# Eight head products of a linear-attention kernel spread two, one, one and four over the four tiles of a sequence, with LayerNorm a sequence and a half ahead

## The chip, the cores and the metric

One core of a Trainium2 chip runs the kernel in one launch. The engines are TensorE (PE, with its weight loads as PEld), VectorE (DVE), ScalarE (ACT), GpSimd (POOL) and SyncE (SP, which issues every DMA here); each works through its own queue in order and waits on semaphores. The metric is device time in microseconds (us), a median of runs. The explanation uses one profiled execution, in which every instruction has a start and a duration.

## What is computed

For x of 16 sequences × 512 rows × 128, all float32:

```python
xn = layernorm(x)                                     # over the last axis
q, k, v = xn @ Wq.T, xn @ Wk.T, xn @ Wv.T             # 8 heads of 128
g = sigmoid(xn @ Wg.T + bg)                           # one gate per row and head
q, k = rms_norm(q) * qk_gain, rms_norm(k)
# in chunks of 64 rows, per head:
y_in    = softmax(mask(q @ k.T / sqrt(128))) @ v      # inside the chunk
y_cross = q @ state                                   # state of the chunks before
state   = state * prod(g) + k.T @ v
s = (y_in + y_cross) @ Wo.T
xr, xk = mu * xn + (1 - mu) * shifted(xn)             # one mu each
f = sigmoid(xr @ W_r.T) * (relu(xk @ W_k.T)**2 @ W_v.T)
out = x + s * silu(f)
```

## The kernel before

Work goes sequence by sequence (s = 0 to 15), and in a sequence by four tiles of 128 rows (j = 0 to 3, two chunks each). The setup folds weights: Wq and Wk of a head into one 128×128 matrix `a`, Wv and Wo into one. So instead of q and k the kernel makes, per head, `p_raw` = a · xT over the whole sequence (a **P product**, eight per sequence), scores are p_q · xT, and v already carries Wo. Projections of q and k are made only for their row norms.

- **A product** (`product`, L425) is three float32r matmuls of 512 columns (high·high, high·low, low·high) into one of two banks, PJ0 and PJ1. Product n waits until the product two before it has been read (`proj_read`, counted in order). Per tile and for the tile after it there are six projections: 0 to 3, which ScalarE squares and sums (`squares`), and 4 and 5, v, which ScalarE copies (`vp`). Each P product is copied by ScalarE into `p_raw`.
- **A tile on PE**: projections 0 and 1 for the next tile; the **turn** (L460: eight transposes of the last tile's softmax `att`); projection 2; `attend` (L472: att · v of the last tile); projection 3; the **scores** (L573), which wait for VectorE's `p_q`; then, by tile, `r_stage` and `k_stage` (j = 0), the transposes of the next sequence's xn (j = 1, into a bank of the increments), P products (j = 2 and 3, four each), `cross`, the two v projections, `increment`. `v_stage` of the feed-forward stands in tile 1, `z_stage` (gate inputs of the next sequence) in tile 2 and `gate_stage` (L401) at its end.
- **A tile on VectorE**: `p_q` = p_raw × factors (L968; the factors of the row norms come back by DMA, spread over the partitions); work that varies by tile; then `own` (four instructions, L997 and L998, which read the scores), mask, row maximum, subtraction, ScalarE's exp, sum, reciprocal, `att`; then the state update from the increments. `log_g` (L862, the input of `gate_stage`) stands in tile 2 behind the subtraction. GpSimd makes the other half of `att` (L1147) as soon as the reciprocal is there; the turn waits for both halves.
- **LayerNorm** of sequence s+1: statistics and shift on VectorE in tile 0 ahead of `own`; `norm_stage` (two small ScalarE instructions, logarithm and exponential) between the squares of projections 2 and 3 of tile 0; `xn_stage` ahead of the exp of tile 0; the transposes in tile 1; `xT_lo` on VectorE in tile 2.
- The order is written out by hand; nothing is planned at run time. SyncE's queue per sequence: factors of tile 1 out and in, x of sequence s+2, out of s-1, residual, factors of the other tiles.

## Time and profile before

| | |
|---|---|
| median of 3 runs (lowest, highest) | 970.99 us (969.94, 971.60) |
| profiled execution, and its span from first to last instruction | 971.35 us, 969.6 us |
| busy: PE / VectorE / ScalarE / GpSimd | 95% / 89% / 76% / 62% of the span |
| mean granted TensorE clock | 0.996 of full speed |

The profiled execution's time is 1.75 us more than its span (launch and end). Busy shares are means over the span; matmuls overlap, so PE's share is no measure of what it could still take on. In the rows below a line begins with start and duration in us; "x8" is the number of instructions merged; a bracket at its end is the idle time of the engine before it and who ended it.

### The profile page before, as it was taken

Reading aid. Unit: us, or ns where it says so; the run is one execution under the profiler, and the core shown is the slowest. Engines: PE = TensorE matmul, PEld = TensorE weight load, DVE = VectorE, ACT = ScalarE, POOL = GpSimd, SP = SyncE. Lnnn points to the kernel's source line nnn. Section 1 sums busy time; section 2 is a strip of 40 time slices with the busy share of each in tenths; the row PEclk is TensorE's granted clock in tenths of the full one; section 3 lists DMA queues with packets and bytes.
Section 4 is the critical chain, followed back from the end, with each engine's and each line's share of the span. In section 5 each row is a group of like instructions: output and inputs, shape, how many; then the busy total and the mean of one; then the engine's idle time right before and its main releaser. Section 6 shows DMA issues by size and latency. Waiting matters only on the chain.

```text
span 969.6 us, 17944 instructions
## 1 busy us (share of the span) xinstructions
PE 916.9 (95%) x5820; PEld 777.4 (80%) x5820; DVE 863.8 (89%) x1378; ACT 741.1 (76%) x3105; POOL 602.6 (62%) x511
## 2 busy tenths in 40 slices
PE   6899999999999999999999999999999999999996
PEld 5588787888888788787887888888887887878885
DVE  5798998989989898998989989899898989989896
ACT  5777878788787877778788787887878778787771
POOL 1485666757567485665757567485674856567583
PEclk9999999999999999999999999999999999999998
DMA  4212313213222222313213222122313213122131
GB/s 117 101 54 88 121 45 121 89 45 121 88 78 88 89 77 88 114 53 110 98 46 120 67 98 88 64 102 88 109 56 110 75 69 121 48 107 88 45 110 55
DMA packets 41004, 83.67 MB, mean 86 GB/s; under 512 B 3528, under 2 KB 32592, under 8 KB 32720
## 3 DMA queue, kind: packets, MB, share of 16 engines
q1 hardware_dynamic: 40912, 82.53, 24.1%
q8 instruction: 47, 0.77, 0.3%
q14 instruction: 45, 0.37, 0.1%
HBM read 77.80 MB, written 4.72 MB: 85 GB/s over the span
## 4 chain that ended last, share of the span: by engine, by line
PE 55%; DVE 27%; ACT 11%; issue 4%; POOL 2%; DMA 1%; POOLq 0%; ACTq 0%; DVEq 0%
PE PJ L429 25%; PE OUT L472 9%; PE SC L573 7%; PE OUT L480 6%; DVE r_sig L871 5%; PE SC L460 5%; ACT vp L715 3%; POOL att L1147 2%; ACT xn L631 2%; DVE p_q L968 2%; DVE own L1010 2%; DVE total L1017 2%; DVE woT L920 2%; ACT wqk_in L701 2%; DVE own L998 1%
## 5 line engine op out<-in xcount | busy, mean ns | idle before, releaser
L701 ACT ACTIVATE wqk_in<-PJ 128x128 f32<-128x128 f32 x1008 | 266.1, 293 | 13.4 <-PE PJ L429 11.9
L701 ACT ACTIVATION_READ_ACCUMULATOR wqk_in<-PJ 128x1 f32 x1008 | 225.8, 225 | 0.0
L1147 POOL TENSOR_TENSOR att<-own,inv_total 64x512 f32<-64x512 f32 x64 | 94.9, 1483 | 184.6 <-DVE inv_total L1019 184.6
L429 PE MATMUL PJ<-w_hi,xT_hi 128*128 128x512 f32 x384 | 180.2, 469 | 13.9 <-ACT vp L715 12.9
L429 PE MATMUL PJ<-w_lo,xT_hi 128*128 128x512 f32 x384 | 151.7, 395 | 0.0
L429 PE MATMUL PJ<-w_hi,xT_lo 128*128 128x512 f32 x384 | 151.6, 395 | 0.0
L1114 POOL TENSOR_TENSOR wo_in<-p_q,q_decay 128x512 f32<-128x512 f32 x96 | 123.2, 1301 | 32.7 <-DVE p_q L968 32.7
L1125 POOL TENSOR_TENSOR v_lo<-wv_in,v_hi 128x512 fp32r<-128x512 f32 x96 | 123.5, 1307 | 18.8 <-ACT v_hi L653 18.8
L1104 POOL TENSOR_TENSOR wv_in<-vp,v_scale 128x512 f32<-128x512 f32 x96 | 125.3, 1324 | 11.1 <-ACT vp L715 7.4
L968 DVE TENSOR_TENSOR p_q<-p_raw,factors 128x512 f32<-128x512 f32 x128 | 117.7, 960 | 15.9 <-DMA factors<-factors_hbm 13.0
L472 PEld LDWEIGHTS OUT<-vp,attT 128*128 128x128 f32 x1024 | 125.2, 193 | 6.6 <-DVE sg L1052 1.2
L573 PEld LDWEIGHTS SC<-xT,p_q 128*128 128x128 f32 x1024 | 124.9, 193 | 6.4
L472 PE MATMUL OUT<-vp,attT 128*128 128x128 f32 x1024 | 126.0, 277 | 0.9 <-DVE sg L1052 0.9
L573 PE MATMUL SC<-xT,p_q 128*128 128x128 f32 x1024 | 125.2, 276 | 0.0
L429 PEld LDWEIGHTS PJ<-w_hi,xT_hi 128*128 128x128 f32 x384 | 72.6, 189 | 47.3 <-ACT vp L715 19.1
L696 ACT ACTIVATE p_raw<-PJ 128x512 f32<-128x512 f32 x124 | 73.8, 596 | 46.8 <-PE PJ L429 44.8
L1137 POOL TENSOR_TENSOR woT<-woT,decay 128x512 f32<-128x512 f32 x64 | 80.0, 1272 | 45.9 <-PE OUT L480 45.9
L480 PEld LDWEIGHTS OUT<-woT,wo_in 128*128 128x128 f32 x768 | 97.7, 191 | 5.6
L480 PE MATMUL OUT<-woT,wo_in 128*128 128x128 f32 x768 | 100.1, 275 | 0.0
L715 ACT ACTIVATE vp<-PJ 128x512 f32<-128x512 f32 x128 | 73.8, 590 | 32.7 <-PE PJ L429 32.3
L746 ACT ACTIVATE attT<-SC 128x512 f32<-128x512 f32 x126 | 68.5, 596 | 38.5 <-PE SC L460 38.5
L429 PEld LDWEIGHTS PJ<-w_hi,xT_lo 128*128 128x128 f32 x384 | 72.2, 188 | 17.0
(155 smaller groups left out, 1934.8 us busy)
## 6 DMA issues: line engine op xcount, KB each, us to landing
factors<-factors_hbm SPq DMA_DIRECT2D x64, 1024.0 KB, 4.6
xs<-in_x SPq DMA_DIRECT2D x16, 256.0 KB, 4.8
y<-in_x SPq DMA_DIRECT2D x16, 256.0 KB, 2.8
out<-y SPq DMA_DIRECT2D x15, 256.0 KB, 2.3
factors_hbm<-factorsT SPq DMA_DIRECT2D x64, 8.0 KB, 1.3
wqk_in<-in_Wq SPq DMA_DIRECT2D x1, 512.0 KB, 4.5
wqk_in<-in_Wk SPq DMA_DIRECT2D x1, 512.0 KB, 4.4
wo_in<-in_Wo SPq DMA_DIRECT2D x1, 512.0 KB, 5.0
```

Source lines behind the costliest of these rows:

```text
L429: last = pe.matmul(pb[:, :], lhsT, rhs, start=(i == 0), stop=(i == len(hi_lo_pairs) - 1))
L472: last = pe.matmul(OUT[:, j * D:(j + 1) * D], attT[j % 2][:, h, :], vp[j % 2][:, h * D:(h + 1) * D], start=(j == 0 and h == 0), stop=(h == ...
L480: last = pe.matmul(OUT[:, j * D:(j + 1) * D], p_dec[:, h, :], state[:, h, :], start=(h == 0), stop=False)
L573: last = pe.matmul(SC[:, h * P:(h + 1) * P], p_q[j % 2][:, h, :], xT[par][:, 1 + j * P:1 + (j + 1) * P], start=(j not in PE_MASKS), stop=( ...
L701: last = act.activation(dst[:, k * HB + i, 0:D], PJ[k % 2][:, i * D:(i + 1) * D], ACT.Square, accum_out=ssq[b][:, k * HB + i:k * HB + i + 1])
L715: act.activation(vp[b][:, i * BANK:(i + 1) * BANK], PJ[i][:, :], ACT.Copy).then_inc(proj_read, 1)
L968: dve.tensor_tensor(p_q[b][:, hs, :], p_raw[par][:, hs, j * P:(j + 1) * P], factors[b][:, hs, :], ALU.mult).then_inc(pq_ready, 1)
L1104: pool.tensor_tensor(v_scaled[:, cs].rearrange("p (h d) -> p h d", h=HB), vp[b][:, cs].rearrange("p (h d) -> p h d", h=HB), v_scale[:, hs] ...
L1114: pool.tensor_tensor(p_dec[:, hs, :].rearrange("p h (a t) -> p (h a) t", a=2), p_q[b][:, hs, :].rearrange("p h (a t) -> p (h a) t", a=2), ...
L1125: pool.tensor_tensor(v_lo[:, cs], v_scaled[:, cs], v_hi[:, cs].bitcast(F32), ALU.subtract)\
L1137: pool.tensor_tensor(state[:, hs, :], state[:, hs, :], decay[par][:, 0, j, hs].rearrange("p (h o) -> p h o", o=1) .broadcast_to([P, HB, D] ...
L1147: pool.tensor_tensor(att[b][CH:P, :, CH:P], own[b][CH:P, :, :], inv_total[b][CH:P, :].rearrange("p (h o) -> p h o", o=1) .broadcast_to([CH ...
```

## The change

- **P products**: two in tile 0 (heads 0 and 1), one in tile 1 (head 2), one in tile 2 (head 3), four in tile 3. The product numbers are laid out anew, and the bank follows the product's number.
- **LayerNorm one sequence earlier**: the statistics of sequence s+2 stand at the end of VectorE's tile 0, behind the second state update; `norm_stage` is the first of ScalarE's tile 1; the shift in VectorE's tile 1; `xn_stage` in ScalarE's tile 2; the transposes behind the scores of tile 3, into the bank MI; `xT_lo` at the end of VectorE's tile 3, from MI instead of SBUF. Sequence 1 gets all this ahead of the loop.
- **The residual add** `y` goes from VectorE to GpSimd, behind `v_lo` of tile 0. **ScalarE** in tile 0 takes P and v ahead of `k_stage`. **PE** runs `gate_stage` ahead of the last increment. **SyncE** loads x of s+2 ahead of the factors of tile 1.

```diff
+        P_HEADS = ((0, 1), (2,), (3,), (4, 5, 6, 7))
+        P_JOBS = ((4, 6), (4,), (4,), (4, 5, 8, 9))
+        V_JOBS = ((5, 7), (5, 6), (5, 6), (6, 7))
...  PE, ahead of the loop
+            pe.wait_ge(factorsT_ready, 1)
+            xT_stage(1, 1)
...  PE, behind the scores of a tile
-                    if j == 1 and not last_s:
-                        pe.wait_ge(state_ready, s * 6 + 1)
-                        xT_stage(s + 1, 1 - par)
...
+                    if j == NT - 1 and s + 2 < NSEQ:
+                        xT_stage(s + 2, par)
+                    make_p(0)
+                    if j == 0:
+                        make_v(0)
+                        factorsT_stage(1, g + 2)
+                        increment(s, j, 0)
+                        k_stage(s)
+                        make_p(1)
+                        make_v(1)
+                        increment(s, j, 1)
+                    elif j < NT - 1:
+                        cross(s, j, 0)
+                        factorsT_stage((j + 1) % 2, g + 2)
+                        cross(s, j, 1)
+                        make_v(0)
+                        increment(s, j, 0)
+                        make_v(1)
+                        if j == 2 and not last_s:
                             gate_stage(s + 1)
+                        increment(s, j, 1)
+                    elif nxt:
+                        cross(s, j, 0)
+                        factorsT_stage((j + 1) % 2, g + 2)
+                        make_p(1)
+                        make_v(0)
+                        cross(s, j, 1)
+                        make_v(1)
+                        make_p(2)
+                        make_p(3)
...  ScalarE, ahead of the loop
+            norm_stage(1)
+            xn_stage(1, 1)
+            xT_stage(1, 1)
...  ScalarE, a tile
+                    if j == 1 and s + 2 < NSEQ:
+                        norm_stage(s + 2)
                     if nxt:
                         squares(nb, job(s, j, 0), 0)
...
-                    if j == 0 and not last_s:
-                        norm_stage(s + 1)
...
+                    if j == NT - 1 and s + 2 < NSEQ:
+                        xT_stage(s + 2, par)
+                    if j == 0:
+                        take_p(0)
+                        take_v(0)
                         factorsT_stage(nb, g + 2)
...
+                        if j == 2 and s + 2 < NSEQ:
+                            xn_stage(s + 2, par)
+                        take_v(0)
...  behind exp
+                    if j == 0 and not last_s:
+                        take_p(1)
+                    take_v(1)
                     if j == 0:
                         k_stage(s)
...  VectorE, ahead of the loop
+            norm_stats(1)
+            shift_stage(1)
+            xlo_stage(1, 1)
...  VectorE, a tile
-                        if not last_s:
-                            norm_stats(s + 1, 1 - par, x_loads(s, par))
-                            shift_stage(s + 1)
+                    if j == 1 and s + 2 < NSEQ:
+                        shift_stage(s + 2)
...
-                            xlo_stage(s + 1, 1 - par)
                             z_stage(s + 1)
...
                         state_update(s, j, 1)
-                    if j == 0 and not first:
-                        dve.wait_ge(sg_ready, s)
-                        dve.wait_ge(residual_in, s * 16)
-                        dve.tensor_tensor(y_flat, sg[:, :], y_flat, ALU.add)\
-                            .then_inc(y_ready, 1)
+                    if j == 0 and s + 2 < NSEQ:
+                        norm_stats(s + 2)
...
                         silu_stage(s, par)
+                        if s + 2 < NSEQ:
+                            xlo_stage(s + 2, par)
...  GpSimd, tile 0
+                            if s > 0:
+                                y_stage(s - 1)
```

## Rows read from the trace of the kernel before

**Rows 1.** Stretches: busy time (and instructions) of PE, PEld, DVE, ACT, POOL; clock; DMA.
```profile
440.70:499.20 58.50, 56.39 (x361) 47.90 (x360) 53.33 (x85) 46.22 (x194) 37.63 (x32) 1.00 0.24 87
947.70:950.70 3.00, 0.38 (x2) 0.00 (x0) 2.89 (x6) 1.28 (x3) 2.02 (x2) 0.94 0.74 306
950.70:953.70 3.00, 2.92 (x14) 2.96 (x15) 1.54 (x3) 1.19 (x2) 1.89 (x2) 0.50 0.02 5
```
**Rows 2.** VectorE's timeline, sequence 7 into 8: the first own of each tile.
```profile
448.57 0.41 DVE L997 TENSOR_TENSOR own<-SC,factors 64x256 f32<-64x256 f32 x1
...
462.33 0.41 DVE L997 TENSOR_TENSOR own<-SC,factors 64x256 f32<-64x256 f32 x1
...
478.10 0.35 DVE L997 TENSOR_TENSOR own<-SC,factors 64x256 f32<-64x256 f32 x1
...
492.21 0.35 DVE L997 TENSOR_TENSOR own<-SC,factors 64x256 f32<-64x256 f32 x1
...
507.07 0.41 DVE L997 TENSOR_TENSOR own<-SC,factors 64x256 f32<-64x256 f32 x1
```
**Rows 3.** PE's timeline, sequences 6 and 7.
```profile
428.43 1.04 PE L460 MATMUL SC<-ident,att 128*128 128x128 f32 x8
...
442.38 1.03 PE L460 MATMUL SC<-ident,att 128*128 128x128 f32 x8
...
446.87 1.95 PE L573 MATMUL SC<-xT,p_q 128*128 128x128 f32 x16
...
453.33 0.40 PE L429 MATMUL PJ<-w_hi,xT_hi 128*128 128x512 f32 x1
...
453.80 0.39 PE L429 MATMUL PJ<-w_hi,xT_lo 128*128 128x512 f32 x1
454.99 0.50 PE L429 MATMUL PJ<-w_hi,xT_hi 128*128 128x512 f32 x1 [0.80 <-ACT vp L715]
...
456.87 0.48 PE L429 MATMUL PJ<-w_hi,xT_hi 128*128 128x512 f32 x1
...
461.03 1.95 PE L573 MATMUL SC<-xT,p_q 128*128 128x128 f32 x16
...
470.41 1.07 PE L460 MATMUL SC<-ident,att 128*128 128x128 f32 x8 [0.90 <-POOL att L1147]
```
**Rows 4.** VectorE's timeline, sequence 7: statistics, state update, gate inputs.
```profile
446.53 0.86 DVE L824 BATCH_NORM_STATS2 stats<-xs 128x6 f32<-128x128 f32 x4
...
455.02 1.29 DVE L920 COPY woT<-BK 128x512 f32<-128x512 f32 x2
...
474.79 0.19 DVE L852 TENSOR_TENSOR zb<-MI,bg_all 128x32 f32<-128x32 f32 x1 [0.62 <-PE MI L395]
...
483.02 0.51 DVE L862 SCALAR_TENSOR_TENSOR log_g<-zb,z_l1p 64x32 f32<-64x32 f32 x3
```
**Rows 5.** ScalarE's timeline, sequence 7: first and last of four squares, a copy.
```profile
448.29 0.26 ACT L701 ACTIVATE wqk_in<-PJ 128x128 f32<-128x128 f32 x1
...
449.19 0.22 ACT L701 ACTIVATION_READ_ACCUMULATOR wqk_in<-PJ 128x1 f32 x1
...
463.45 0.60 ACT L641 ACTIVATE xT<-BK 128x512 f32<-128x512 f32 x1 [0.49 <-PE BK L389]
```
**Rows 6.** GpSimd's timeline, sequence 7: its half of att in tile 2.
```profile
484.63 1.48 POOL L1147 TENSOR_TENSOR att<-own,inv_total 64x512 f32<-64x512 f32 x1 [1.45 <-DVE inv_total L1019]
```
**Rows 7.** PE's timeline, sequence 15: the scores of tile 0.
```profile
914.87 1.95 PE L573 MATMUL SC<-xT,p_q 128*128 128x128 f32 x16
```
**Rows 8.** VectorE's timeline, sequence 15: the first own of tile 0.
```profile
915.96 0.42 DVE L997 TENSOR_TENSOR own<-SC,factors 64x256 f32<-64x256 f32 x1 [1.33 <-PE SC L573]
```
**Rows 9.** VectorE's timeline, sequence 0: first p_q, first own.
```profile
34.16 2.98 DVE L968 TENSOR_TENSOR p_q<-p_raw,factors 128x512 f32<-128x512 f32 x2
...
39.62 0.41 DVE L997 TENSOR_TENSOR own<-SC,factors 64x256 f32<-64x256 f32 x1
```
**Rows 10.** ScalarE's timeline, sequence 0: LayerNorm of sequence 1.
```profile
42.11 1.63 ACT L631 ACTIVATE xn<-xs,shift,rstd 128x128 f32<-128x128 f32 x4
```

More of the change, by code:

```diff
@@ L323, in run @@
             def run(s, par, last):
-                spread_factors(1, s * NT + 2)
                 if s + 2 < NSEQ:
@@ L579, in run @@
                         attend(s, par, j - 1)
-                    makes_p = j >= 2 and not last_s
                     if j == 0:
                         r_stage(s)
-                    if j == 1 and not last_s:
-                        pe.wait_ge(state_ready, s * 6 + 1)
-                        xT_stage(s + 1, 1 - par)
-                    for half in range(2):
-                        if makes_p:
-                            p_stage(s + 1, 1 - par, p_heads(j, half), job(s, j, p_at(half)))
-                        if j == NT - 1 and half == 1 and nxt:
-                            project(np_, nj, job(s, j, v_at(s, j)), (4,))
-                        if j > 0:
-                            cross(s, j, half)
-                            if half == 0 and nxt:
-                                factorsT_stage((j + 1) % 2, g + 2)
@@ L595, in run @@
-                    for half in range(2):
-                        if nxt and not (j == NT - 1 and half == 0):
-                            project(np_, nj, job(s, j, v_at(s, j) + half), (4 + half,))
-                        if j == 0 and half == 0:
-                            factorsT_stage((j + 1) % 2, g + 2)
-                        if j < NT - 1:
-                            increment(s, j, half)
-                        if j == 0 and half == 0:
-                            k_stage(s)
-                    if makes_p:
-                        p_stage(s + 1, 1 - par, p_heads(j, 2), job(s, j, p_at(2)))
-                        if j == 2:
-                            gate_stage(s + 1)
-                        p_stage(s + 1, 1 - par, p_heads(j, 3), job(s, j, p_at(3)))
+                    if j == NT - 1 and s + 2 < NSEQ:
+                        xT_stage(s + 2, par)
@@ new lines, in make_p, with make_v @@
+                    def make_p(i):
+                        if not last_s:
+                            p_stage(s + 1, 1 - par, P_HEADS[j][i:i + 1], job(s, j, P_JOBS[j][i]))
+                    def make_v(half):
+                        if nxt:
+                            project(np_, nj, v_job(s, j, half), (4 + half,))
+                    make_p(0)
[15 more added lines that the diff above has]
+                        if j == 2 and not last_s:
+                            gate_stage(s + 1)
+                        increment(s, j, 1)
[8 more added lines that the diff above has]
+                        make_p(3)
+                    else:
+                        cross(s, j, 0)
+                        cross(s, j, 1)
@@ L740, in _ @@
             for i in range(2):
-                v_stage(0, H + 4, i, 0)
+                v_stage(0, H + 4 + i, i, 0)
+            norm_stage(1)
+            xn_stage(1, 1)
+            xT_stage(1, 1)
             def attT_stage(b, g):
@@ L796, in run @@
                         .then_inc(exp_ready, 1)
+                    if j == 0 and not last_s:
+                        take_p(1)
+                    take_v(1)
                     if j == 0:
                         k_stage(s)
-                    if nxt:
-                        for i in range(1 if j in V_BEFORE_EXP else 0, 2):
-                            v_stage(nb, job(s, j, v_at(s, j)), i, g)
                     if j == 1:
                         f_stage(s)
-                    if makes_p:
-                        p_stage(s + 1, 1 - par, p_heads(j, 2), job(s, j, p_at(2)))
-                        if j == 2:
-                            decay_stage(s + 1, 1 - par)
-                        p_stage(s + 1, 1 - par, p_heads(j, 3), job(s, j, p_at(3)))
+                    if j == 2 and not last_s:
+                        decay_stage(s + 1, 1 - par)
+                    if j == NT - 1:
+                        take_p(2)
+                        take_p(3)
             sequences(run)
@@ L963, in run @@
                     if j == 0:
-                        dve.wait_ge(proj_read, H + 4 if first else job(s - 1, NT - 1, p_at(3)) + 1)
+                        dve.wait_ge(proj_read, H + 4 if first else job(s - 1, NT - 1, P_JOBS[NT - 1][-1]) + 1)
                     dve.wait_ge(factors_in, g * 16 + 16)
```

94 lines of the change are left out of this document (49 added, 45 removed).

## The prediction

> **What bounds the kernel now.** I read first the table of stretches for one steady sequence, then VectorE's and PE's timelines of the same stretch, then ScalarE's and GpSimd's rows in it, and last the head and the end. A sequence takes 58.50 us, in which PE is busy 56.39, VectorE 53.33, ScalarE 46.22 and GpSimd 37.63 [rows 1]. No engine fills it, so the pace is set by a ring: PE's scores, VectorE's softmax with ScalarE's exp inside, GpSimd's half of att, PE's turn, and on to the next scores. The start of the first own of each tile cuts that ring into four links: 13.76 (tile 0 to 1), 15.77, 14.11 and 14.86 us, together 58.50 [rows 2]. PE's own waits show where cover is missing: 0.80 us before the second projection of tile 1, for a copy of v by ScalarE, and 0.90 before the turn in tile 2, for GpSimd's att [rows 3]. P products moved to tiles 0 and 1 stand where PE waits. The question is what the four links become.
>
> **What the work costs.** PE's instructions are the same in number. A product is three matmuls 0.23 apart, so 0.70 (453.33 to 453.80, and one step more) [rows 3]: tile 0 gets 1.40 us, tile 1 0.70, tile 2 loses 2.10. A turn's eight transposes take 1.04 by their row, so I put the four that move from tile 1 to tile 3 at 0.5. An own starts 1.09 after its scores when nothing else holds it [rows 7, 8].
>
> **Link 1, from the own of tile 0.** The scores come 6.46 ahead of the next tile's first projection [rows 3]; with two P products that is 7.86, which is 6.77 after own. The tile's last increment ends about 0.2 later (a matmul of 0.39 in steps of 0.23), and VectorE's second state copy, half of 1.29 [rows 4], ends at 7.56. Only then come the statistics. From their start to the first square behind `norm_stage` passed 1.76 us (446.53 to 448.29) [rows 4, 5]; since `norm_stage` now stands ahead of all squares of tile 1, they start at 9.32. The four of the first projection take 1.12 (448.29 to 449.41) [rows 5] and end at 10.44. PE's third projection needs that bank, so it starts at 10.49; without the wait it would start 6.77 + 1.40 + 0.82 for the turn = 8.99. This is a new wait of 1.5 us on PE, and behind it are queued attend, `v_stage`, the fourth projection and the scores; ScalarE's attT, v_hi and the other squares are late with it. From the third projection to the scores 4.16 (456.87 to 461.03) [rows 3], then 1.09: own of tile 1 at 15.74, against 13.76. The old wait of 0.80 goes, as ScalarE copies P and v before the two `k_stage` instructions, but the new one is larger. Bounds: 14.24 without the wait (8.99 + 4.16 + 1.09), 16.0 if the statistics meet a busy VectorE.
>
> **Link 2, tile 1 to 2.** The turn of tile 1 starts 8.08 after own (462.33 to 470.41), set by GpSimd's att. PE's own work from scores to that turn is 9.38 less some 1.0 of waiting, less 0.5 for the transposes, plus 0.78 for P: about 8.7 from the scores, 7.6 from own. P covers half of that wait and no more, since the 8.08 are VectorE's, ScalarE's and GpSimd's. After the turn come attend and `z_stage`; VectorE's zb starts 4.38 after the turn (470.41 to 474.79) and already waited 0.62 for it behind `xT_lo` [rows 3, 4]. `xT_lo` leaves this place, but VectorE then waits longer for zb; the gate inputs, the sum and the reciprocal behind it still end where they ended. Link 2 stays 15.77. Bounds: 15.3 if the subtraction meets an idle GpSimd, 15.8.
>
> **Link 3, tile 2 to 3.** Here the cover is taken away. GpSimd's att of tile 2 ends at 486.11, which is 8.01 after own [rows 2, 6], so the turn can start at 8.1. PE went from the turn of tile 1 to that of tile 2 in 16.52 (470.41 to 428.43 + 58.50) [rows 3]. Without three P products and some 0.5 of waiting it needs 13.9; own of tile 2 lies 7.69 after the turn of tile 1, so the turn is ready at 15.8. That is a new wait of about 1.9 us, and most of it shows at `gate_stage`, which now precedes the last increment: its input log_g ends 5.43 after own (483.02 + 0.51) [rows 4]. The link itself is VectorE's unbroken work and stays 14.11; by PE it would be 8.1 + 4.1 + 1.09 = 13.3, the lower bound.
>
> **Link 4, tile 3 to the next tile 0.** From the turn of tile 2 to that of tile 3 PE needs 13.95 (428.43 to 442.38) [rows 3], four P products before and after; transposes add 0.5, and of the short waits for ScalarE's reads at the end I expect 0.3 to go: 14.15. From there to the scores 4.49 (442.38 to 446.87) and to own 1.09. Counted from own of tile 2: 8.2 + 14.15 + 4.49 + 1.09 = 27.93, less link 3: 13.82. It falls by 1.04: the statistics and the shift no longer hold own behind the scores (446.87 to 448.57 was 1.70), and the turn of tile 2 comes nearer its own. Bounds 13.4 to 14.1.
>
> **Off the path.** The residual add goes to a GpSimd that is busy 37.63 of 58.50 [rows 1] and waits for ScalarE in that place; if that cover were gone, the feed-forward's sigmoid would be a GpSimd addition late, and VectorE's reciprocals after it. `xn_stage` in ScalarE's tile 2 (1.63 [rows 10]) lies in the 4 us in which exp waits for own. SyncE's load of x, put ahead of the factors of tile 1, waits for nothing then.
>
> **Sum.** 15.74 + 15.77 + 14.11 + 13.82 = 59.44, that is +0.94 a sequence, for the 14 sequences that have one two ahead: +13.2. In sequence 14 link 1 is 14.24 (+0.5) and link 4 loses transposes and waits (about -1.0); sequence 15 gains perhaps 0.2 from the add: -0.7.
>
> Head: VectorE's first p_q started at 34.16 [rows 9]; now the statistics start there. `norm_stage` is done 1.86 later, the shift at about 36.4, xn (1.63 [rows 10]) at 38.1, PE's transposes at 38.7, ScalarE's two copies (0.60 each [rows 5], overlapping) at 39.9, the first squares at 41.0, the second at 42.0. PE's fourth projection follows them; with it, the mask product and 1.09, the first own is at about 44.3 instead of 39.62. PE stands idle some 5 us in this. At the end of the run, a stretch of 3.00 us in which PE idles 2.62 is followed by 3 us at a granted clock of 0.50, 1.2 GHz, in which work takes twice as long [rows 1]. I add 0.5 for it: +5.2 (4.6 at full clock, 7.0 with the half clock up to the scores).
>
> The page "TensorE: Matmul & The Clock Gate" of the Trainium skill (What's actually happening) calls the throttled clock the default and says that activity releases it. By that the head's gap would surely end at half clock, and the head would be nearer 7.0 than 4.6.
>
> Against the profiled execution: 971.35 + 13.2 - 0.7 + 5.2 = 989.0. That execution was 0.36 above the median of the runs, so I predict **988.7**, 1.8% slower.
>
> **Rivals.**
> 1. *The wait for the norm pair does not arise*: VectorE's statistics are ready before ScalarE has finished `k_stage`, and link 1 is 14.24. The sequence is 57.94, -0.56; 14 × -0.56 - 0.7 + 5.2 = -3.3: 967.7, faster. It decides once that wait is under 0.24 us. For it: VectorE idles 5 us a sequence. Against: the statistics stand behind an increment that PE issues last in the tile. 0.12.
> 2. *An even exchange*: P covers what it uncovers, a sequence stays 58.50, and only the head and the last sequences count: 970.99 + 4.5 = 975.5. The waits of 0.80 and 0.90 that go, and the 1.04 of link 4, speak for it. 0.14.
> 3. *The half clock in the loop*: the new waits of 1.5 and 1.9 us, longer than 0.80 and 0.90 at clock 1.00 [rows 1, 3], bring the granted clock down once a sequence. Three us at half clock cost 1.5: 14 × 1.5 on top, 1010. Against it: 2.62 us is the shortest idle time in these rows that was followed by it. 0.06.
> By the sentence of that page of the Trainium skill, rival 3 would be likelier than I make it; no row here shows a wait in the loop between 0.90 and 2.6 us to judge by.
>
> **How the numbers follow.** The forecast has 0.68, by itself from 978 to 999: links at their bounds together give -0.3 to +1.6 a sequence, which I narrow as they are not all at one end, and the head 4.6 to 7.0. The range goes from 971, where rival 2 lies inside, to 1002. About 0.2% of this time, 2 us, is what a measurement can tell from no change. Faster by more: rival 1 less its edge, 0.11. Within it: 0.05. Slower: 0.84.
>
> **What would show it.** Links of 15.7, 15.8, 14.1 and 13.8 between the first owns. About 1.5 us a sequence in which PE's product waits for ScalarE's squares, and ScalarE itself first for VectorE's statistics. A wait of 1.7 us of `gate_stage` for log_g. About 0.5 left before the turn in tile 2, no wait before the second projection of tile 1. The first own near 44.3. If links 1 and 3 show no new waits of over 1 us on PE, the prediction is wrong.

## The result and the profile after

The changed kernel takes 1022.71 us (median of 4 runs, 1021.28 to 1024.21) against 971.30 for the kernel before beside it (4 runs, 969.94 to 973.80): ratio 1.0526, 95% interval 1.0500 to 1.0553. It is slower, as forecast, but by 51 us, not by 18, and outside the range. The profiled execution took 1021.28, its span is 1019.5.

The links first, as in [rows 2]. VectorE's timeline of the changed kernel, sequence 6 into 7: the first own of each tile, and what stands ahead of own of tile 2.

```profile
414.53 0.42 DVE L1031 TENSOR_TENSOR own<-SC,factors 64x256 f32<-64x256 f32 x1 [1.34 <-PE SC L573]
...
423.20 0.28 DVE L862 BATCH_NORM_AGGREGATE mean_var<-stats 128x2 f32<-128x6 f32 x3
...
430.40 0.42 DVE L1031 TENSOR_TENSOR own<-SC,factors 64x256 f32<-64x256 f32 x1 [0.55 <-PE SC L573]
...
442.89 0.19 DVE L885 TENSOR_TENSOR zb<-MI,bg_all 128x32 f32<-128x32 f32 x1 [1.15 <-PE MI L394]
443.11 0.58 DVE L889 SCALAR_TENSOR_TENSOR z_neg<-zb 128x32 f32<-128x32 f32 x1
443.62 1.55 DVE L914 TENSOR_SCALAR f_exp<-f_exp 128x512 f32<-128x512 f32 x1
445.20 1.75 DVE L917 RECIPROCAL f_exp<-f_exp 128x256 f32<-128x256 f32 x1
446.87 0.35 DVE L1031 TENSOR_TENSOR own<-SC,factors 64x256 f32<-64x256 f32 x1
...
451.88 0.49 DVE L895 SCALAR_TENSOR_TENSOR log_g<-zb,z_l1p 64x32 f32<-64x32 f32 x3
...
461.05 0.35 DVE L1031 TENSOR_TENSOR own<-SC,factors 64x256 f32<-64x256 f32 x1
...
475.10 0.42 DVE L1031 TENSOR_TENSOR own<-SC,factors 64x256 f32<-64x256 f32 x1 [1.35 <-PE SC L573]
```

The four links are 15.87, 16.47, 14.18 and 14.05 us, together 60.57 against 58.50. From zb to own of tile 2 VectorE has no idle time, but two instructions on the way are longer: z_neg, 0.19 us in the kernel before, takes 0.58, and the addition behind it (the 1 + exp of a sigmoid, L914) 1.55. GpSimd's timeline of the same microseconds (the trace calls p_dec wo_in):

```profile
441.16 2.49 POOL L1150 TENSOR_TENSOR wo_in<-p_q,q_decay 128x512 f32<-128x512 f32 x2
443.61 2.69 POOL L1161 TENSOR_TENSOR v_lo<-wv_in,v_hi 128x512 fp32r<-128x512 f32 x2
```

z_neg ends at 443.69, as GpSimd's p_dec ends at 443.65. The addition begins just after v_lo has begun, and ends at 445.17, some 0.3 after the first half of v_lo. The same place in the kernel before, VectorE and GpSimd:

```profile
475.02 0.19 DVE L856 SCALAR_TENSOR_TENSOR z_neg<-zb 128x32 f32<-128x32 f32 x1
475.13 1.27 DVE L881 TENSOR_SCALAR f_exp<-f_exp 128x512 f32<-128x512 f32 x1
```

```profile
473.58 2.53 POOL L1114 TENSOR_TENSOR wo_in<-p_q,q_decay 128x512 f32<-128x512 f32 x2
476.08 2.70 POOL L1125 TENSOR_TENSOR v_lo<-wv_in,v_hi 128x512 fp32r<-128x512 f32 x2
```

There the addition met one operation of GpSimd, the second half of p_dec. zb stood 1.21 us behind the start of p_dec (473.58 to 474.79 [rows 4]); in the changed kernel it stands 1.73 behind (441.16 to 442.89). GpSimd is half a microsecond ahead because its scaling of v before p_dec (wv_in) takes 2.48 instead of 3.00; why it does was not tested.

TensorE's and ScalarE's timelines of the same sequence, the waits that answer to [rows 3]:

```profile
425.13 0.50 PE L430 MATMUL PJ<-w_hi,xT_hi 128*128 128x512 f32 x1 [1.42 <-ACT wqk_in L718]
...
438.49 1.06 PE L461 MATMUL SC<-ident,att 128*128 128x128 f32 x8 [0.43 <-POOL att L1185]
...
452.43 0.46 PE L400 MATMUL MI<-log_g,all_ones 128*128 128x96 f32 x2 [2.28 <-DVE log_g L895]
...
455.10 1.06 PE L461 MATMUL SC<-ident,att 128*128 128x128 f32 x8
```

```profile
423.51 0.30 ACT L639 ACTIVATE ln_var<-mean_var,eps 128x4 f32<-128x4 f32 x1 [0.92 <-DVE mean_var L862]
```

The wait of the third projection for the squares is there with 1.42, ScalarE's norm pair in front of it waits 0.92 for VectorE's statistics, and the gate matmul waits 2.28 for log_g, which with own of tile 2 comes later than the prediction had it.

The table of stretches of the changed kernel (columns as in [rows 1]): 3.5 us around the gate wait of sequence 5, the 3.4 us behind it, all of sequence 6, all of sequence 5.

```profile
386.90:390.40 3.50, 1.52 (x7) 0.90 (x5) 3.39 (x6) 1.78 (x4) 1.99 (x2) 1.00 0.58 225
390.41:393.82 3.41, 3.10 (x8) 2.58 (x9) 3.27 (x8) 0.53 (x4) 1.48 (x1) 0.50 0.18 72
...
414.53:475.10 60.57, 56.23 (x362) 48.17 (x361) 53.65 (x84) 46.48 (x196) 37.80 (x33) 1.00 0.24 84
352.86:414.52 61.66, 57.35 (x362) 49.34 (x361) 53.64 (x83) 46.45 (x197) 37.43 (x33) 0.97 0.24 83
```

After the gate wait, in which TensorE was busy 1.52 of 3.50 us, comes a stretch of 3.41 us at a granted clock of 0.50, 1.2 GHz. Nine of the fourteen sequences of the loop (0 to 13) have such a stretch, and sequence 14 has one. Such a sequence takes some 61.8 us, with link 3 and link 4 longer (14.65 and 14.84); one without it takes 60.57.

The 49.9 us by which the two profiled spans differ, term by term:

| term | predicted | measured |
|---|---|---|
| first own (39.62 before) | +5.2 | +5.4 (45.05) |
| 14 sequences, undisturbed | +13.2 | 14 × 60.57 = 847.98 against 818.45: +29.5 |
| half clock in the loop, some late transfers of factors | 0 | 860.40 - 847.98 = +12.4 |
| sequences 14 and 15 and the end | -0.7 | +2.1 - 0.8 + 1.2 = +2.5 |

### The profile page after: what moved, and what is told of

It is laid out like the page before. It is cut to its first block, busy times and chain, and to the rows that moved or that the text cites. A ratio compares the mean times of both kernels' runs of the same rounds, so it can differ in the third digit from the quotient of the medians.

```text
span 1019.5 us, 17958 instructions
## 1 busy us (share of the span) xinstructions
PE 929.8 (91%) x5820; PEld 796.2 (78%) x5820; DVE 867.8 (85%) x1363; ACT 746.0 (73%) x3105; POOL 601.2 (59%) x526
## 4 chain that ended last, share of the span: by engine, by line
PE 57%; DVE 29%; ACT 5%; DMA 3%; issue 2%; POOL 2%; POOLq 0%; ACTq 0%; DVEq 0%
PE PJ L430 22%; PE OUT L473 11%; PE SC L573 8%; PE OUT L481 5%; PE SC L461 4%; DVE own L1044 3%; DVE f_exp L917 3%; POOL att L1185 2%; DVE top L1042 2%; DVE f_exp L914 2%; DVE att L1047 2%; DVE own L1032 2%; DVE own L1038 2%; DMA factors<-factors_hbm 2%; DVE total L1051 2%
## 5 line engine op out<-in xcount | busy, mean ns | idle before, releaser
L718 ACT ACTIVATION_READ_ACCUMULATOR wqk_in<-PJ 128x1 f32 x1008 | 233.3, 237 | 0.0
L430 PE MATMUL PJ<-w_hi,xT_hi 128*128 128x512 f32 x384 | 173.6, 452 | 20.2 <-ACT wqk_in L718 19.8
L430 PE MATMUL PJ<-w_lo,xT_hi 128*128 128x512 f32 x384 | 155.7, 405 | 0.0
L430 PE MATMUL PJ<-w_hi,xT_lo 128*128 128x512 f32 x384 | 154.9, 403 | 0.0
L1150 POOL TENSOR_TENSOR wo_in<-p_q,q_decay 128x512 f32<-128x512 f32 x96 | 120.9, 1278 | 51.1 <-DVE p_q L1004 51.1
L1140 POOL TENSOR_TENSOR wv_in<-vp,v_scale 128x512 f32<-128x512 f32 x96 | 111.6, 1183 | 11.1 <-ACT vp L732 7.4
L1175 POOL TENSOR_TENSOR woT<-woT,decay 128x512 f32<-128x512 f32 x64 | 77.6, 1233 | 67.9 <-PE OUT L481 67.9
L430 PEld LDWEIGHTS PJ<-w_hi,xT_hi 128*128 128x128 f32 x384 | 75.8, 197 | 41.9 <-ACT wqk_in L718 24.4
L430 PEld LDWEIGHTS PJ<-w_hi,xT_lo 128*128 128x128 f32 x384 | 74.6, 194 | 18.1
```

The lines of the kernel that those rows point to most:

```text
L430: last = pe.matmul(pb[:, :], lhsT, rhs, start=(i == 0), stop=(i == len(hi_lo_pairs) - 1))
L718: last = act.activation(dst[:, k * HB + i, 0:D], PJ[(first_job + k) % 2][:, i * D:(i + 1) * D], ACT.Square, accum_out=ssq[b][:, k * HB + i ...
L1140: pool.tensor_tensor(v_scaled[:, cs].rearrange("p (h d) -> p h d", h=HB), vp[b][:, cs].rearrange("p (h d) -> p h d", h=HB), v_scale[:, hs] ...
L1150: pool.tensor_tensor(p_dec[:, hs, :].rearrange("p h (a t) -> p (h a) t", a=2), p_q[b][:, hs, :].rearrange("p h (a t) -> p (h a) t", a=2), ...
L1175: pool.tensor_tensor(state[:, hs, :], state[:, hs, :], decay[par][:, 0, j, hs].rearrange("p (h o) -> p h o", o=1) .broadcast_to([P, HB, D] ...
```

## Experiments

Links are medians of the sequences without half clock or a late transfer (VectorE's p_q waiting for its factors); with p in tile 2 that is one sequence. Ratios are to runs of the kernel before on the same chip.

| run | links 1 to 4 | sum | us | ratio (95%) |
|---|---|---|---|---|
| before | 13.76, 15.77, 14.11, 14.86 | 58.50 | 971.30 | |
| changed | 15.87, 16.47, 14.18, 14.05 | 60.57 | 1022.71 | 1.0526 (1.0500 to 1.0553) |
| norm later | 15.0, 16.3, 14.18, 14.06 | 59.55 | 1014.37 | 1.0423 (1.0380 to 1.0467) |
| filler | 15.87, 16.47, 14.16, 14.06 | 60.56 | 1006.75 | 1.0354 (1.0336 to 1.0372) |
| GpSimd waits | 15.87, 15.34, 13.88, 14.06 | 59.15 | 988.73 | 1.0157 (1.0130 to 1.0184) |
| p in tile 2 | 15.88, 16.24, 13.77, 14.66 | 60.55 | 1030.26 | 1.0591 (1.0569 to 1.0613) |
| norm later, GpSimd waits | 15.0, 15.2, 13.87, 14.05 | 58.11 | 978.20 | 1.0063 (1.0035 to 1.0091) |
| norm later, f_exp first | 15.0, 14.03, 14.85, 14.05 | 57.92 | 971.78 | 1.0003 (0.9985 to 1.0021) |
| before, GpSimd waits | 13.77, 15.14, 14.73, 14.85 | 58.50 | 970.99 | 0.9995 (0.9986 to 1.0005) |
| gate last | 15.87, 16.47, 14.16, 14.06 | 60.56 | 1008.38 | 1.0385 (1.0363 to 1.0406) |
| gate aside | 15.1, 14.0, 15.30, 14.03 | 58.37 | 979.39 | 1.0065 (1.0044 to 1.0086) |
| exp first | 15.15, 13.87, 14.94, 14.03 | 58.01 | 974.68 | 1.0023 (1.0007 to 1.0039) |
| y on VectorE | 16.47, 16.47, 14.17, 14.06 | 61.17 | 1022.06 | 1.0500 (1.0476 to 1.0525) |
| p in tile 2, norm later | 14.80, 16.49, 13.76, 14.69 | 59.74 | 1000.60 | 1.0278 (1.0254 to 1.0303) |
| the same, shift in a gap | 14.11, 15.95, 13.77, 14.67 | 58.49 | 979.89 | 1.0076 (1.0053 to 1.0099) |
| the same, GpSimd waits | 14.10, 14.82, 14.50, 14.69 | 58.11 | 973.21 | 1.0003 (0.9987 to 1.0019) |
| together | 14.40, 14.15, 14.75, 13.61 | 56.90 | 956.87 | 0.9836 (0.9815 to 0.9857) |

**The norm pair later.**

```diff
 (ScalarE)
-                    if j == 1 and s + 2 < NSEQ:
-                        norm_stage(s + 2)
                     if nxt:
                         squares(nb, job(s, j, 0), 0)
...
                         squares(nb, job(s, j, 0), 2)
+                    if j == 1 and s + 2 < NSEQ:
+                        norm_stage(s + 2)
 (VectorE)
-                    if j == 1 and s + 2 < NSEQ:
-                        shift_stage(s + 2)
                     if j == 1:
                         r_stage(s, 1)
                         v_stage(s)
+                    if j == 1 and s + 2 < NSEQ:
+                        shift_stage(s + 2)
```

> Edit: ScalarE's pair of the norm (logarithm and exponential of the variance) goes in tile 1 from ahead of the first squares to between the third and the fourth; VectorE's shift goes behind ffn. Theory (TensorE's ring sets link 1, and the pair at the head of ScalarE's tile 1 holds the squares): the 1.42 us wait of TensorE's third projection ahead of 425.13 goes, link 1 falls from 15.87 to 14.5 (between 14.2 and 14.8), 14 sequences by 1.4 take about 19 us off, to some 1003 us, the episodes of half clock staying or changing by a few. Rival (VectorE's own chain through statistics and reciprocal sets link 1, the wait of TensorE is only its shadow): link 1 stays at 15.6 or more and the time within 3 us of 1022.

TensorE's 1.42 us of waiting is gone, but link 1 falls by 0.9 (to 14.80 to 15.3) instead of 1.4, link 2 by 0.2, and the half clock stays, in ten of the fourteen sequences. Link 1 has a second bound just below the first; VectorE's timeline of that run, the end of link 1 in sequence 6:

```profile
421.16 0.69 DVE L909 TENSOR_TENSOR ffn<-MI,r_sig 128x512 f32<-128x512 f32 x1
421.76 0.79 DVE L868 SCALAR_TENSOR_TENSOR shift<-mean_var,rstd 128x4 f32<-128x4 f32 x1
422.47 0.41 DVE L1031 TENSOR_TENSOR own<-SC,factors 64x256 f32<-64x256 f32 x1
```

No bracket stands behind own: VectorE runs up to it without a wait, with 0.79 us of shift on the way.

**Filler, and the gate last.** One adds spare work to TensorE, the other only reorders.

```diff
 (filler)
+                            pe.wait_ge(zb_done, s + 2)
+                            for _ in range(9):
+                                pe.matmul(MI[:, :], a_hi[:, 0:D], xT_hi[1 - par][:, :], start=True, stop=True)
                             gate_stage(s + 1)
 (gate last)
+                        increment(s, j, 1)
                         if j == 2 and not last_s:
                             gate_stage(s + 1)
-                        increment(s, j, 1)
```

> Edit: nine spare fp32r products of 512 columns (0.235 us each, 2.1 us) on TensorE ahead of the gate matmul of tile 2, where it waits 2.3 us for log_g; they add work to TensorE and take none away. Theory (TensorE's idleness at that wait is what the 3.4 us of half clock in ten of fourteen sequences follow from, and they cost 1.2 to 1.3 us each, 12.9 in all): the stretches of 0.50 between the head and the end vanish, the links of all sequences are 15.9, 16.5, 14.2, 14.0, and the time falls by 11 to 14 us, to about 1010. Rival (the half clock comes from the waits of tile 1 or from somewhere else, or costs nothing on the path): as many stretches as before and a time of 1020 to 1026.

> Edit: in tile 2 TensorE's gate matmul goes behind the last increment. Theory (TensorE's wait for log_g is not on the ring of tile 2, since the turn behind it waits for att anyway, but the half clock comes of it): the gate wait falls by the 0.7 us of the increment to 1.6, links 1, 2 and 4 as they are, link 3 at 14.2 or a little less, and if the shorter wait leaves fewer stretches of half clock, up to 13 us less: 1009 to 1022. Rival (the gate wait delays the increment, and state_update and the turn with it, on the ring): link 3 falls by 0.5 or more in the sequences without half clock too, 1008 or less.

The tables of stretches, first of the filler, then of the gate last:

```profile
120.00:300.00 180.00, 173.13 (x1096) 147.94 (x1096) 159.45 (x248) 137.94 (x574) 112.62 (x96) 1.00 0.25 85
300.00:600.00 300.00, 290.01 (x1837) 248.12 (x1836) 265.33 (x408) 230.78 (x960) 187.61 (x159) 1.00 0.24 82
600.00:990.00 390.00, 373.57 (x2385) 320.40 (x2384) 345.83 (x523) 294.66 (x1241) 250.42 (x212) 1.00 0.25 85
```

```profile
60.00:990.00 930.00, 862.39 (x5541) 740.00 (x5540) 817.21 (x1259) 708.21 (x2960) 584.88 (x497) 1.00 0.25 84
```

Both hold a granted clock of 1.00 through the loop. Links 1 to 4 are those of the undisturbed sequences to within 0.03, and the times are 16 and 14 us below that of the changed kernel: nine more matmuls a sequence made it faster. So the half clock follows TensorE's idleness at the gate. It costs some 11 of the 12.4 us in the loop, about 1.2 in each of nine sequences; the rest is late transfers, of which the loop of the filler has none and that of the gate last one. The gate wait by itself costs nothing on the ring: filled or shortened, it leaves the links as they are, and with the gate last the turn waits 0.78 for att instead. The wait at the gate is 1.61 us there, and no half clock followed it.

**GpSimd waits.**

```diff
 (GpSimd)
                     if j < NT - 1:
+                        if j == 2:
+                            pool.wait_ge(fone_done, s + 1)
                         for half in range(2):
                             pool.wait_ge(vhi_ready, s * 6 + 2 * j + half + 1)
```

> Edit: in tile 2 GpSimd's subtraction for v_lo waits until VectorE's addition for f_exp is done; nothing else. Theory (link 2's extra 0.7 us is VectorE standing behind GpSimd's operations on shared memory access: z_neg 0.58 ends with p_dec, the addition 1.55 ends 0.3 after half of v_lo): the addition falls from 1.55 to 0.41 to 0.7 us, link 2 from 16.47 to about 15.5, and with it the total by 10 to 16 us, to some 1009, v_lo starting half a microsecond later with no one waiting. Rival (the addition is as long by itself, or what follows it is what own of tile 2 waits for): addition 1.5, link 2 16.4, time within 3 us of 1022.

VectorE's and GpSimd's timelines of that run, the place that answers to 443.11 to 446.87 above:

```profile
429.04 0.58 DVE L889 SCALAR_TENSOR_TENSOR z_neg<-zb 128x32 f32<-128x32 f32 x1
429.55 0.41 DVE L914 TENSOR_SCALAR f_exp<-f_exp 128x512 f32<-128x512 f32 x1
430.00 1.75 DVE L917 RECIPROCAL f_exp<-f_exp 128x256 f32<-128x256 f32 x1
431.67 0.35 DVE L1031 TENSOR_TENSOR own<-SC,factors 64x256 f32<-64x256 f32 x1
```

```profile
427.09 2.49 POOL L1150 TENSOR_TENSOR wo_in<-p_q,q_decay 128x512 f32<-128x512 f32 x2
430.04 2.52 POOL L1163 TENSOR_TENSOR v_lo<-wv_in,v_hi 128x512 fp32r<-128x512 f32 x2 [0.46 <-DVE f_exp L914]
```

The one wait takes 34 us off, more than twice the 10 to 16 of the theory. The addition falls from 1.55 to 0.41, link 2 by 1.13 and, as log_g comes earlier and the gate wait shrinks to 0.85, link 3 by 0.3: 1.42 a sequence, 20 us in the loop. With the shorter gate wait the half clock is gone from the loop, which is some 11 more. So 1.1 us of the addition was standing behind GpSimd. The page "Advanced Engine Details and Errata" of the Trainium skill (VectorE Performance Modes, Mode Summary) says that VectorE's second port to SBUF is shared with GpSimd, so that GpSimd's instructions and those of VectorE that use both ports block each other. The traces agree, with 0.41 against 1.55 us for the addition, though they do not show which ports it uses.

**The kernel before, GpSimd waits.**

```diff
 (kernel before, GpSimd's p_dec)
                             pool.wait_ge(pq_ready, g * 2 + half + 1)
+                            if j == 2 and half == 1:
+                                pool.wait_ge(fone_done, s + 1)
```

> Edit: the kernel before with one wait more: in tile 2 GpSimd's second half of p_dec waits until VectorE's addition for f_exp is done. Theory (the addition is blocked in the kernel before as well, 1.27 us against 0.41 unblocked, and VectorE sets own of tile 2 there): addition 0.41 to 0.5, link 2 from 15.77 to 14.9 to 15.1, the time 10 to 13 us less, 958 to 962. Rival (in the kernel before own of tile 2 would next stand behind the scores, or the later p_dec holds the cross products): time within 3 us of 971.

The addition is blocked in the kernel before too, and falls from 1.27 to 0.42; VectorE's timeline of this run:

```profile
417.12 0.42 DVE L881 TENSOR_SCALAR f_exp<-f_exp 128x512 f32<-128x512 f32 x1
417.57 1.75 DVE L884 RECIPROCAL f_exp<-f_exp 128x256 f32<-128x256 f32 x1
419.24 0.35 DVE L997 TENSOR_TENSOR own<-SC,factors 64x256 f32<-64x256 f32 x1
...
433.58 0.35 DVE L997 TENSOR_TENSOR own<-SC,factors 64x256 f32<-64x256 f32 x1
```

Link 2 falls by 0.63, link 3 grows by 0.62, and the time does not move. The rival was right in its result: with four products p in tile 2, TensorE shows no wait over 0.2 us between the turn of tile 1 and the scores of tile 3, so that an own of tile 2 that comes sooner waits later. In the changed kernel three of these products are gone, and the same blocked instruction costs 34 us.

**P back in tile 2, with LayerNorm still ahead.**

```diff
-        P_HEADS = ((0, 1), (2,), (3,), (4, 5, 6, 7))
-        P_JOBS = ((4, 6), (4,), (4,), (4, 5, 8, 9))
-        V_JOBS = ((5, 7), (5, 6), (5, 6), (6, 7))
+        P_HEADS = ((), (), (0, 1, 2, 3), (4, 5, 6, 7))
+        P_JOBS = ((), (), (4, 5, 8, 9), (4, 5, 8, 9))
+        V_JOBS = ((4, 5), (4, 5), (6, 7), (6, 7))
-            starts = (0, 8, 15, 22) if s < NSEQ - 1 else (0, 6, 12)
+            starts = (0, 6, 12, 22) if s < NSEQ - 1 else (0, 6, 12)
...  TensorE and ScalarE: the orders of tile 2 as in the kernel before
```

> Edit: the products p back to none, none, four and four for the four tiles, with the orders of the kernel before in tile 2; LayerNorm stays a sequence and a half ahead and the transposes in the fourth tile. Theory (two causes: the norm pair makes link 1 long, the lack of products in tile 2 makes the gate wait and the half clock): the gate wait of 2.3 us and the stretches of half clock in the loop vanish, link 3 stays at 14.1, link 4 at 14.0, link 2 at 15.8 to 16.5, link 1 between 14.4 (two products less of TensorE) and 15.9 (VectorE's statistics come no sooner): sum 58.5 to 60.5 for each sequence without a term for the clock, a time of 985 to 1010. Rival (the place of the products is the whole loss): links as in the kernel before, 58.5, and a time of 971 to 978. Rival (LayerNorm ahead is the whole loss): 1015 or more.

My theory failed: no gate wait, but 1030. TensorE's timeline and the table of stretches of this run:

```profile
428.24 0.50 PE L430 MATMUL PJ<-w_hi,xT_hi 128*128 128x512 f32 x1 [2.05 <-ACT wqk_in L721]
```

```profile
428.20:431.00 2.80, 2.76 (x16) 2.62 (x17) 2.80 (x5) 2.80 (x12) 2.09 (x2) 0.77 0.31 94
431.00:435.16 4.16, 4.16 (x26) 4.02 (x26) 1.64 (x3) 2.16 (x16) 2.73 (x3) 0.74 0.00 0
```

VectorE's statistics come no sooner, so TensorE, with two products less in tile 0, waits 2.05 instead of 1.42, and the half clock moves into link 1, in thirteen of fourteen sequences (17.4 to 17.5 in most, 15.88 in the one without). That one sequence takes 60.55 against 60.57: at full clock the products two, one, one and four cost no more than none, none, four and four, and what both lose on 58.50 came with LayerNorm ahead.

**y back on VectorE.**

```diff
 (VectorE, tile 0, ahead of norm_stats(s + 2); y_stage leaves GpSimd)
+                    if j == 0 and not first:
+                        dve.wait_ge(sg_ready, s)
+                        dve.wait_ge(residual_in, s * 16)
+                        dve.tensor_tensor(y_flat, sg[:, :], y_flat, ALU.add).then_inc(y_ready, 1)
```

> Edit: the changed kernel with the addition of the residual, y, back on VectorE in tile 0, ahead of the statistics of the sequence after the next, and gone from GpSimd. Theory (VectorE's statistics release the norm pair, and with it TensorE's third projection of tile 1): the statistics come 0.7 to 1.3 us later, link 1 is 16.6 to 17.2, longer waits of TensorE there may bring half clock of 1.5 us into link 1 as well, the time 1032 to 1055. Rival (TensorE's own work sets link 1): time within 3 us of 1022.

The time alone would speak for the rival. But link 1 is 0.60 longer (a little less than expected), with the wait of TensorE's third projection at 2.01 us, and only five sequences of the loop happen to have half clock: 14 × 0.6 = 8.4 came in, and what half clock and late transfers add to the loop fell from 12.4 to 5.1. VectorE's statistics do set link 1. Why this run has fewer such stretches, I did not find out.

**What holds link 1 besides, and what LayerNorm ahead costs.** The kernel with p in tile 2 and the norm pair later, the same with the shift ahead of VectorE's wait for ScalarE's exponential in tile 1, and that with GpSimd's wait.

```diff
 (VectorE, second and third run)
+                    if j == 1 and s + 2 < NSEQ:
+                        shift_stage(s + 2)
                     dve.wait_ge(exp_ready, g + 1)
```

> Edit: the kernel with p back in tiles 2 and 3 (none, none, four, four), and the norm pair and shift later in tile 1. Theory (in that kernel the norm pair made link 1 long, 15.88 instead of 13.76, and the half clock followed from TensorE's waits there): link 1 13.8 to 14.4, no half clock in the loop, link 2 16.2, link 3 13.8, link 4 14.7, sum 58.5 to 59.1, a time of 976 to 988 with the head's 5.4. Rival (link 1 is held by something else that comes with LayerNorm ahead, the statistics themselves or the order of the transfers): link 1 15.5 or more, time 1010 or more.

> Edit: the kernel with p in tiles 2 and 3 and the norm pair later, and VectorE's shift goes from ahead of own in tile 1 into the time there in which VectorE waits for ScalarE's exponential. Theory (VectorE's chain from own of tile 0 to own of tile 1 has no idle time in that run, so statistics and shift make its 14.80): link 1 falls by the shift's 0.7 us to 14.1, link 2 stays at 16.5, the time is 8 to 11 us less than with the shift ahead of own, about 990. Rival (TensorE's scores set own of tile 1 at 14.80): link 1 and time as in that run, 1000.

> Edit: the same, and GpSimd's wait ahead of v_lo in tile 2. Theory (LayerNorm ahead costs nothing but the norm pair, the place of statistics and shift, and the blocked addition): link 1 14.1, link 2 15.4 to 15.6, links 3 and 4 13.8 and 14.7, sum 57.9 to 58.3, under the 58.5 of the kernel before, a time of 972 to 980, what is left over the kernel before being the head's 5.4 and the end. Rival (with the products in tile 2 TensorE sets links 2 and 3 together, as in the kernel before): what link 2 gains link 3 loses, sum 59, 985 to 990.

In the first, link 1 stands at 14.80, above what I expected, and the half clock is gone but for one stretch. In the second the shift takes 0.7 off link 1 and 0.5 off link 2, 20 us in all with 8 to 11 expected. So VectorE's own work makes the 14.80. In the third, the gain of link 2 (1.13) goes for two thirds into link 3 (+0.73), as in the kernel before: the theory's sum of 58.1 and the rival's mechanism both came. With the norm pair and the shift moved and the addition no longer blocked, 973.21 us stand beside 973.62 of the kernel before: LayerNorm ahead then costs the loop nothing, 58.11 against 58.50, which pays for the head.

**Putting it together.** First the changed kernel with the norm pair later and GpSimd's wait at once; then f_exp ahead of zb; then three versions of what comes next. The diff leaves out the lines that are shown above, and those that take a moved call from its old place.

```diff
 (f_exp first: VectorE; GpSimd's p_dec of tile 2 waits for fone_done)
                     if j == 2:
+                        f_stage(s, 0)
                         if not last_s:
                             z_stage(s + 1)
-                        f_stage(s, 0)
 (gate aside: the same, TensorE's gate last, and on VectorE in tile 2)
                     dve.reciprocal(inv_total[b][:, :], total[:, :]).then_inc(inv_ready, 1)
+                    if j == 2 and not last_s:
+                        gate_stage(s + 1)
 (exp first: the same, on ScalarE, where the copy stood ahead of exp)
-                        take_v(0)
...  behind exp
+                    if 0 < j < NT - 1:
+                        take_v(0)
                     take_v(1)
 (together: f_exp first, shift in the gap, and VectorE's log_g in tile 2 here)
                         state_update(s, j, 1)
+                    if j == 2 and not last_s:
+                        gate_stage(s + 1)
 (and TensorE's gate in tile 3, with ScalarE's decays behind the copies of that turn)
                         turn((j + 1) % 2, g - 1)
+                    if j == NT - 1 and not last_s:
+                        gate_stage(s + 1)
```

> Edit: the norm pair and the shift later in tile 1 (as in the run with the norm pair alone) and GpSimd's wait ahead of v_lo in tile 2 (as in that run), both. Theory (two separate terms, link 1 held by the norm pair and link 2 by the blocked addition, and no half clock once TensorE's waits are short): links 14.8 to 15.3, 15.3, 13.9, 14.1, sum 58.1 to 58.6, no stretch of 0.50 in the loop, and a time of 988.7 less 14 times 0.6 to 1.05, or 974 to 980. Rival (what link 1 gains link 2 gives back, since TensorE and GpSimd then come to tile 2 no sooner): sum 59 and a time of 985 to 990.

> Edit: the norm pair and the shift later in tile 1; in tile 2 VectorE's addition and reciprocal for f_exp ahead of zb and z_neg, where it waited 1.15 us for z; GpSimd's products for p_dec there wait until that addition is done. Theory (in tile 2 VectorE's chain sets own, 2.4 us behind the scores): own of tile 2 comes 1 to 2.2 us sooner than with TensorE's clock at full, link 2 14.3 to 15.0, the gate wait under 1 us, no half clock, sum of links 57.3 to 58.2 and a time of 960 to 975, about that of the kernel before or under it. Rival (own then stands behind the scores, or p_dec now comes too late for the cross products and TensorE waits): link 2 15.3 or more, or link 3 14.6 or more, and a time of 980 or more.

> Edit: the kernel of the run with the norm pair later and f_exp first, and in tile 2 besides VectorE's log_g behind inv_total instead of ahead of total, and TensorE's gate matmul behind the last increment. Theory (in tile 2 VectorE's way from own to inv_total sets the turn of the next tile, log_g with 1.26 us stands in it, and TensorE loses 0.80 us at the gate and 0.26 at the turn): link 3 falls from 14.85 to 13.8 to 14.3, the other links stay at 15.0, 14.05, 14.05, sum 56.9 to 57.4, and the time is 957 to 964, below the kernel before. Rival (the gate then comes so late that the decays or the turn wait for it): link 3 or link 4 longer by as much as is gained, 968 or more.

> Edit: the kernel of the run with the gate aside, and in tiles 1 and 2 ScalarE's exponential ahead of its first copy of v. Theory (the exponential then starts 0.3 us sooner in tile 1, and with it total, inv_total and the turn of the next tile, where TensorE waits 1.08 us): link 2 falls by 0.3, at most 0.5, the time by 3 to 6 us against that run. Rival (the copy of v half a microsecond later holds TensorE's second half of v, or TensorE is the bound in both tiles): the same time within 1 us, or more.

> Edit: the kernel with the norm pair later and f_exp first; besides, shift in VectorE's wait for the exponential of tile 1, log_g behind VectorE's last state_update of tile 2 (where GpSimd is idle), TensorE's gate matmul in tile 3 behind the turn and ScalarE's decays behind the copies of that turn. Theory (VectorE sets own of tile 3, with log_g blocked behind GpSimd at 1.26 us, and TensorE the rest): log_g 0.4 to 0.5 us, link 3 from 14.85 to 13.6 to 14.2, link 1 14.6 to 15.0, links 2 and 4 about 14.1, sum 56.6 to 57.2, time 953 to 962, below the kernel before. Rival (the gain of link 3 comes back in link 4, TensorE being the bound from turn to turn): sum 57.6 or more, time 966 or more.

The first adds up as expected. With f_exp first the time is in the expected range, but link 2 goes from 15.2 to 14.03 and link 3 takes most of it back (13.87 to 14.85), as the rival had it. The gate aside was a miss: link 3 went to 15.30. TensorE's, VectorE's and GpSimd's timelines of that run:

```profile
434.00 0.46 PE L400 MATMUL MI<-log_g,all_ones 128*128 128x96 f32 x2 [1.40 <-DVE log_g L895]
```

```profile
432.63 1.32 DVE L895 SCALAR_TENSOR_TENSOR log_g<-zb,z_l1p 64x32 f32<-64x32 f32 x3
```

```profile
432.86 1.04 POOL L1187 TENSOR_TENSOR att<-own,inv_total 64x512 f32<-64x512 f32 x1 [0.52 <-DVE inv_total L1051]
```

I had put log_g where GpSimd starts att: it takes 1.32 us, ends as att ends (433.95 and 433.90), and holds the gate matmul (1.40 us) and VectorE's own half of att, which stands behind it. With the exponential first, 4.7 us came back, but in link 3, not in link 2, where I had put them. In the last run log_g stands where GpSimd is idle; VectorE's timeline of it, with the first own of tile 0, 1, 2, 3 and 0 again:

```profile
386.66 0.42 DVE L1029 TENSOR_TENSOR own<-SC,factors 64x256 f32<-64x256 f32 x1 [1.34 <-PE SC L575]
401.08 0.42 DVE L1029 TENSOR_TENSOR own<-SC,factors 64x256 f32<-64x256 f32 x1 [0.24 <-PE SC L575]
...
412.35 0.42 DVE L914 TENSOR_SCALAR f_exp<-f_exp 128x512 f32<-128x512 f32 x1
415.26 0.42 DVE L1029 TENSOR_TENSOR own<-SC,factors 64x256 f32<-64x256 f32 x1 [0.27 <-PE SC L575]
423.56 0.48 DVE L895 SCALAR_TENSOR_TENSOR log_g<-zb,z_l1p 64x32 f32<-64x32 f32 x3
430.05 0.35 DVE L1029 TENSOR_TENSOR own<-SC,factors 64x256 f32<-64x256 f32 x1
443.60 0.42 DVE L1029 TENSOR_TENSOR own<-SC,factors 64x256 f32<-64x256 f32 x1 [1.33 <-PE SC L575]
```

log_g takes 0.48, the addition 0.42, and own of tiles 1 and 2 waits again for TensorE's scores. What link 3 was to gain came in links 1 and 4 instead (14.40 and 13.61); the sum of 56.90 is in the expected range. At 956.87 us, ratio 0.9836, it beats both kernels.

## Why the prediction missed

- **Sign and ring.** Right: four links, a wait of TensorE for the norm pair, a wait of the gate for log_g, link 4 shorter, the head longer.
- **Head.** +5.2 predicted, +5.4 measured. The half clock came in the head's gap (a granted clock of 0.50 from 35.40 to 42.20 us), and still the head came out nearer 4.6 than 7.0. So close a hit is partly luck: in the profiles of the other kernels with this head, the first own starts between 44.95 and 47.05, which is +5.3 to +7.4.
- **Link 1.** 15.74 predicted, 15.87 measured; the wait 1.5 and 1.42; its cause confirmed by moving the norm pair and by y on VectorE. What would be left without the wait was wrong: I had 14.24 by TensorE alone; the runs show 14.80, made by VectorE with statistics and shift in its chain. With 14.80 a sequence would have been 58.50 by the prediction's other links, and rival 1 not faster.
- **Link 2: the first step that failed.** "Link 2 stays 15.77", bounds 15.3 to 15.8; it became 16.47. I let everything behind z end where it ended before, and asked of GpSimd only whether it helped the removed subtraction. The trace of before had the sign of it: the addition took 1.27 us in most sequences and 0.41 where z_neg, ahead of it, took 0.81. Moved by half a microsecond against GpSimd, z_neg and the addition met two of its operations, one after the other, where they had met one: 0.7 × 14 = 9.8 of the 16 us by which the loop without half clock exceeds its forecast.
- **Link 3.** 14.11 predicted, 14.18 measured; the gate wait 1.7 predicted, 2.28 measured, larger by the lateness of own of tile 2.
- **Link 4.** 13.82 predicted, 14.05 measured: the short waits for ScalarE at the end of tile 3 stayed.
- **The clock: the second step that failed.** The sum had nothing for it in the loop, and rival 3 had 0.06; half clock came in nine of fourteen sequences, at some 11 us in all where the rival had 21. I took the shortest idle time that half clock had followed, 2.62 us, for a bound, though the rows left 0.90 to 2.62 open; here half clock followed waits of 2.05 (p in tile 2) and 2.28, and none followed those of 1.61 (gate last). By the page "TensorE: Matmul & The Clock Gate" of the Trainium skill (What's actually happening), which calls the throttled clock the default, this rival was likelier than I made it, and the trace agrees (0.50 in nine of fourteen sequences).
- **Sequences 14 and 15 and the end.** -0.7 predicted, +2.5 measured; link 2 and the half clock are in them too.
- **The bounds.** Added up, the links' own bounds give -2.3 to +1.5 us a sequence, not -0.3 to +1.6. The measured +2.07 lies above both.

The two failed steps hang together: the blocked addition made the gate wait long enough for the half clock. With GpSimd's wait alone, both are gone, and the kernel takes 988.73 us. That this is the time forecast is luck: its links are 15.87, 15.34, 13.88 and 14.06, where the forecast had 15.74, 15.77, 14.11 and 13.82.

Open: why five of the fourteen sequences (2, 6, 8, 10 and 12) keep the full clock after the same gate wait. Whether the head can be had back was not tried.

## What to carry to other kernels

An instruction that takes several times the shortest of its own kind may be waiting inside its duration, as the addition did here (1.55 against 0.41 us): look for what another engine does at that moment, hold that engine back in a run to see, and cost the instruction anew when a change shifts the two against each other. Work that fills an engine while it waits can be worth more than its own time shows: taken away here, it uncovered what was late behind it and cost the clock besides, so test a suspected wait by filling it before mending it. When a wait goes, ask which chain is next, and how far below.

## What the runs showed of the hardware

- Some VectorE instructions on SBUF that meet a GpSimd tensor_tensor end 0.05 to 0.3 us after it: 0.41 became 1.27 or 1.55 (addition, 128x512), 0.48 became 1.26 to 1.32 (log_g, three of 64x32 or 128x32), 0.19 became 0.58 (z_neg, 128x32). The reciprocal of 128x256 stayed at 1.72 to 1.75 beside the same GpSimd work, and zb, which reads TensorE's bank MI, at 0.19.
- Nine spare matmuls a sequence, 0.235 us each, took 16 us off the run; the granted clock then stayed at 1.00 through the loop.
- A granted clock of 0.50 followed idle times of TensorE of 2.05 us (in 13 of 14 sequences, p in tile 2) and 2.28 (9 of 14, the changed kernel), and none of 1.61 (gate last).
